# Expert table preparation: index compare from a broadcast copy, table clearing and mask cast moved into the attention stage

## The edit

The indices are loaded once more, as a copy of all 4096 on each of the 128 partitions (2 MB into SBUF, ahead of the load of x in the same queue), and one DVE operation compares them with the indices of the partition, on integers and through a strided view. The spreading products on PE and the 32 compares are gone. `earlier`, a scratch array, takes the place of the spread indices. The 17 transfers that clear the table leave `start` and are issued in `attention_wide`, behind the first weight piece that this block loads. The cast of the mask column on DVE, with its wait for the mask's two loads, moves from the head of the DVE program of `attention_wide` into its step 24.

```diff
--- before.py
+++ after.py
@@ -227,6 +227,9 @@
         pool.tensor_tensor(lo, whole, hi.bitcast(FP32), ALU.subtract).then_inc(self.split[kind], 1)
 
 
+MASK_STEP = 24
+
+
 def attention_wide(nc, chip, w, table, ctx_hi, ctx_dram, mask_dram):
 
 
@@ -342,6 +345,8 @@
             for n in range(first_pieces, len(w.pieces)):
                 kind, u, h = w.pieces[n]
                 w.load(sp, n)
+                if n == first_pieces:
+                    table.clear(sp)
                 if kind == "wq" and 1 <= u <= 5:
                     table.clear_rows(sp, 4 * (u - 1) + h)
                 if (kind, h) == ("wq", 0) and u in CONTEXT_AT:
@@ -628,9 +633,10 @@
 
             norm_at = {8 * i + at: (i, part) for i in range(ITEMS_WIDE) if last_unit(i)
                        for part, at in enumerate((16, 20, 21, 22, 23))}
-            dve.wait_ge(s["mask_loaded"], 32)
-            dve.tensor_copy(maskcol[:, :], maskcol8).then_inc(s["maskcol_ready"], 1)
             for t in range(FIRST, WIDE_STEPS + 16):
+                if t == MASK_STEP:
+                    dve.wait_ge(s["mask_loaded"], 32)
+                    dve.tensor_copy(maskcol[:, :], maskcol8).then_inc(s["maskcol_ready"], 1)
                 m = t - 12
                 if 0 <= m < WIDE_STEPS and m // 2 % 2:
                     add_output(m)
@@ -729,16 +735,17 @@
     index, col, row = carve(SETS).bitcast(INT32), carve(SETS).bitcast(INT32), carve(SETS).bitcast(INT32)
     indexf, colf, rowf, dest = carve(SETS), carve(SETS), carve(SETS), carve(SETS)
     before = carve(SETS)
-    earlier = big[:, 4096:4096 + SETS * P].rearrange("p (i s) -> p i s", i=SETS)
+    spread = c.enter_context(nc.sbuf_tensor("index_spread", [P, NSPARSE], INT32))
+    earlier = spread[:, :].bitcast(FP32).rearrange("p (i s) -> p i s", i=SETS)
     weighted = carve(SETS, EXPERTS)
     gate = carve(SETS, EXPERTS)
     flat = lambda a: a.rearrange("p a b -> p (a b)")
 
     with c:
         s = {n: c.enter_context(nc.semaphore(f"{n}_e")) for n in (
-            "const_loaded", "x_loaded", "zeros_ready", "mix_loaded", "atoms_loaded", "importance_loaded", "index_loaded",
+            "const_loaded", "x_loaded", "mix_loaded", "atoms_loaded", "importance_loaded", "index_loaded", "spread_loaded",
             "mix_max", "mix_exp", "mix_ready", "mixT_ready", "mixT_copied", "deltas_ready", "imp_ready",
-            "imp_exp", "weighted_ready", "index_ready", "row_ready", "same_ready", "sums_ready")}
+            "imp_exp", "weighted_ready", "same_ready", "sums_ready")}
         c.callback(clear_semaphores, nc, list(s.values()))
         block = c.enter_context(nc.Block())
 
@@ -749,11 +756,10 @@
             sp.dma_start(chip.const[:, :], const_dram).then_inc(s["const_loaded"], 16)
             sp.dma_start(importance, importance_dram).then_inc(s["importance_loaded"], 16)
             sp.dma_start(atoms, atoms_dram).then_inc(s["atoms_loaded"], 16)
+            sp.dma_start(spread[:, :], index_dram.partition_broadcast(P)).then_inc(s["spread_loaded"], 16)
             sp.dma_start(chip.x[:, 0:NTILE, :], x_dram.rearrange("b (t p) d -> p (b t) d", p=P)).then_inc(s["x_loaded"], 16)
             for n in range(len(weights.first)):
                 weights.load(sp, n)
-            sp.wait_ge(s["zeros_ready"], 1)
-            t.clear(sp)
             sp.wait_ge(s["x_loaded"], 16)
 
         @block.gpsimd
@@ -779,15 +785,7 @@
                                  start=True, stop=True)
             last.then_inc(s["deltas_ready"], 1)
 
-            pe.wait_ge(s["index_ready"], 1)
-            for n in range(SETS // 4):
-                if n >= 2:
-                    pe.wait_ge(s["same_ready"], 4 * (n - 1))
-                for i in range(4 * n, 4 * n + 4):
-                    last = pe.matmul(chip.bank[3 + n % 2][:, P * (i % 4):P * (i % 4 + 1)],
-                                     indexf[:, i:i + 1].to_broadcast([P, P]), chip.ident, start=True, stop=True)
-                last.then_inc(s["row_ready"], 1)
-            pe.wait_ge(s["same_ready"], SETS)
+            pe.wait_ge(s["same_ready"], 1)
             pe.wait_ge(s["weighted_ready"], 1)
             for i in range(SETS):
                 last = pe.matmul(chip.bank[5][:, EXPERTS * i:EXPERTS * (i + 1)], same[:, i, :], weighted[:, i, :],
@@ -804,7 +802,7 @@
 
         @block.vector
         def _(dve):
-            dve.memset(zero, 0.0).then_inc(s["zeros_ready"], 1)
+            dve.memset(zero, 0.0)
             dve.memset(chip.x[:, NTILE:, :], 0.0)
 
             dve.wait_ge(s["mix_loaded"], 16)
@@ -820,7 +818,7 @@
             dve.tensor_copy(indexf, index)
             dve.tensor_scalar(col, index, DIM - 1, None, ALU.bitwise_and)
             dve.tensor_scalar(row, index, DIM.bit_length() - 1, None, ALU.logical_shift_right)
-            dve.drain().then_inc(s["index_ready"], 1)
+            dve.drain()
             dve.tensor_copy(colf, col)
             dve.tensor_copy(rowf, row)
             dve.drain()
@@ -833,15 +831,12 @@
             dve.drain()
             dve.reciprocal(flat(gate), flat(gate))
             dve.drain()
+            dve.wait_ge(s["spread_loaded"], 16)
+            dve.tensor_tensor(same, spread[:, :].rearrange("p (s i) -> p i s", i=SETS),
+                              index.unsqueeze(2).to_broadcast([P, SETS, P]), ALU.is_equal).then_inc(s["same_ready"], 1)
             dve.wait_ge(s["deltas_ready"], 1)
             dve.tensor_tensor(flat(weighted), chip.bank[2][:, 0:SETS * EXPERTS], flat(gate), ALU.mult)\
                .then_inc(s["weighted_ready"], 1)
-
-            for i in range(SETS):
-                if i % 4 == 0:
-                    dve.wait_ge(s["row_ready"], i // 4 + 1)
-                dve.tensor_scalar(same[:, i, :], chip.bank[3 + i // 4 % 2][:, P * (i % 4):P * (i % 4 + 1)],
-                                  indexf[:, i:i + 1], None, ALU.is_equal).then_inc(s["same_ready"], 1)
             dve.drain()
             dve.tensor_tensor(earlier, same, chip.const[:, C_BEFORE:C_BEFORE + P].unsqueeze(1)
                               .to_broadcast([P, SETS, P]), ALU.mult)
```

## The computation

```python
def _L0_ffn_ref(x, gate_w, W, atoms, expert_atom_weights, importance, mask_idx):
    ...
    deltas = jax.nn.softmax(expert_atom_weights, axis=-1) @ atoms
    weighted = deltas * jax.nn.sigmoid(importance)
    rows = mask_idx // H
    cols = mask_idx % H
    vals = jnp.einsum('tk,tks->ts', rw, weighted[top_idx])
    xg = xt[:, cols]
    contrib = jax.ops.segment_sum((xg * vals).T, rows, num_segments=H)
    out = xt @ W.T + contrib.T
...
x = _layernorm(x + _L0_attn_ref(x, ...), axis=-1)
x = _layernorm(x + _L0_xattn_ref(x, ctx_1024, mask_BxS2_bf1, ...), axis=-1)
x = _layernorm(x + _L0_ffn_ref(x, ..., L0_ffn_mask_idx), axis=-1)
...
```

## Baseline

| what | value |
|---|---|
| time, median of 3 runs | 3619.62 us (3618.91 to 3626.66) |
| the profiled execution: its time, its span | 3627.23 us, 3625.4 us |
| PE busy share of the span | 91% |
| PE busy from 0 to 20, 20 to 40, 40 to 60, 60 to 80, 80 to 100 us | 10.38, 18.41, 12.54, 13.68, 17.41 us |
| granted TensorE clock in the same stretches | 1.00, 1.00, 0.54, 0.59, 0.85 |
| share of the DMA engines in the same stretches | 0.87, 0.92, 0.78, 0.07, 0.00 |
| PE busy from 150 to 300 us | 150.00 us |
| GpSimd busy from 40 to 100 us | 0.00 us |
| L846, DVE product over 128 x 4096 fp32, one operation | 4.43 us |
| L787, the 64 records of PE that spread the indices, start and length | 27.47 us, 10.91 us |

### Profiler output for the unedited kernel

How to read it: one execution, slowest core, us unless ns; L and a number is a source line. 1 busy time by engine, 2 the same in 40 slices (tenths; PEclk the granted TensorE clock), 3 DMA queues, 4 the chain that set the end, 5 groups by cost and what they waited for, 6 DMA issues and landing times. The chain is left out here.

```text
span 3625.4 us, 54519 instructions
## 1 busy us (share of the span) xinstructions
PE 3284.1 (91%) x19769; PEld 2516.2 (69%) x19770; DVE 1941.2 (54%) x4740; ACT 1329.4 (37%) x2944; POOL 771.4 (21%) x845
## 2 busy tenths in 40 slices
PE   6999999999999999976976899999999867999995
PEld 6888988887888888853434556555555445787774
DVE  3555665567666766642144445555666554444445
ACT  0444434443444444432112434444555452122120
POOL 1333322222222112124142333342222000000000
PEclk7999989999999999998987999999999878999998
DMA  5211211111111001024341000000000011000001
GB/s 192 54 54 54 54 53 30 36 36 30 30 36 36 24 24 30 12 105 144 134 139 36 3 2 3 17 16 16 8 5 5 2 47 36 12 12 12 23 12 46
DMA packets 110616, 146.80 MB, mean 40 GB/s; under 512 B 23712, under 2 KB 72864, under 8 KB 109288
## 3 DMA queue, kind: packets, MB, share of 16 engines
q1 hardware_dynamic: 95904, 110.80, 9.5%
q0 software_dynamic: 14480, 32.91, 3.0%
HBM read 100.55 MB, written 42.08 MB: 39 GB/s over the span
## 5 line engine op out<-in xcount | busy, mean ns | idle before, releaser
L554 ACT ACTIVATE probs_w<-probs_w,low_w 128x256 f32<-128x256 f32 (+1 forms) x512 | 242.9, 475 | 589.2 <-DVE low_w L599 589.2
L1896 DVE TENSOR_REDUCE mx_n<-bank 128x6 f32<-128x768 f32 (+1 forms) x256 | 279.7, 1093 | 177.3 <-PE bank L1692 112.8
L1823 ACT ACTIVATE probsT_n<-bank 128x768 f32<-128x768 f32 (+1 forms) x256 | 235.6, 920 | 288.3 <-PE bank L1704 288.1
L572 DVE TENSOR_TENSOR probsT_lo_w<-bank,probsT_hi_w 128x384 fp32r<-128x384 f32 (+1 forms) x256 | 159.7, 624 | 124.8 <-ACT probsT_hi_w L537 123.8
L518 PE MATMUL bank<-wo_hi_w,oT_hi_w 128*128 128x512 f32 x512 | 211.5, 413 | 2.1 <-issue 2.1
L518 PE MATMUL bank<-wo_lo_w,oT_hi_w 128*128 128x512 f32 x512 | 204.4, 399 | 0.0
L518 PE MATMUL bank<-wo_hi_w,oT_lo_w 128*128 128x512 f32 x512 | 204.4, 399 | 0.0
L582 DVE TENSOR_SCALAR probs_w<-probs_w,inv_w 128x256 f32<-128x256 f32 (+1 forms) x512 | 188.0, 410 | 20.8 <-issue 0.9
L225 POOL CAST wo_hi_w<-staging_w 128x512 fp32r<-128x512 f32 x64 | 40.0, 624 | 640.9 <-PE bank L518 640.9
L1704 PEld LDWEIGHTS bank<-qT_n,kT_n 50*128 50x128 f32 x1024 | 81.1, 195 | 120.2 <-issue 79.6
L450 PE MATMUL bank<-xT_lo_w,wq_hi_w 128*128 128x512 f32 x512 | 162.1, 398 | 0.0
(11 more groups left out here) (362 smaller groups left out, 8191.1 us busy)
## 6 DMA issues: line engine op xcount, KB each, us to landing
expert_rows<-ctxT_hi_w SPq DMA_DIRECT2D x20, 512.0 KB, 4.4
work_m<-expert_rows SPq DMA_DIRECT2D x40, 256.0 KB, 2.6
expert_products<-work_m POOLq DMA_DIRECT2D x40, 256.0 KB, 2.6
staging_w<-in_L_attn_Wq SPq DMA_DIRECT2D x32, 256.0 KB, 2.9
expert_table<-ctxT_hi_w SPq DMA_DIRECT2D x16, 512.0 KB, 5.5
staging_w<-in_L_attn_Wo SPq DMA_DIRECT2D x32, 256.0 KB, 2.6
staging_w<-in_L_xattn_Wq SPq DMA_DIRECT2D x32, 256.0 KB, 2.7
staging_w<-in_L_xattn_Wo SPq DMA_DIRECT2D x32, 256.0 KB, 2.6
```

What stands on the lines that cost most here:

```text
L554: last = act.activation(pr, pr, ACT.Exp, bias=low[:, n % ROUNDS_OF_PROBS, tile:tile + 1], scale=-1.0, accum_out=den[:, n % ROUNDS_OF_PROBS ...
L572: return dve.tensor_tensor(dst, src, hi.bitcast(FP32), ALU.subtract)
L1823: act.activation(probsT[:, turn_ % SLOT_PAIRS, :, 0:cols], scoreT[:, :, 0:cols], ACT.Exp, scale=SCALE)\
L1896: dve.tensor_reduce(to.rearrange("p t h -> p h t"), seen, AX.X, ALU.max).then_inc(s["scores_read"], 1)
```

## Forecast, written ahead of the run

The change acts in the first 60 us, where no engine is full; PE is full from 150 us on. A block end 7.7 us earlier plus 4.1 us of mask wait, about 12 us, gave 3608 us, range 3600 to 3616.

## On the chip

Run time stayed within half a per cent, down by 0.29%.

| | before | after |
|---|---|---|
| time, median of 12 runs of each | 3625.98 us (3614.44 to 3631.46) | 3613.72 us (3605.82 to 3619.38) |
| ratio | | 0.9971, 95% interval 0.9961 to 0.9981 |
| span of the profiled execution | 3625.4 us | 3612.5 us |

The account below looks back on a forecast made before the run.

Parts of the forecast that it names:

- a first block that ends 7.7 us earlier: First block: its end moves from 51.93 us to about 44.2, 7.7 us earlier.
- a wait that goes: Head of the attention: without the mask wait DVE goes on at 55.3 instead of 59.40 us, 4.1 us more.
- a PE too full behind 150 us to lose it: From 150 us on: PE is full, so the shift of about 12 us should reach the end.
- GpSimd's weight pieces: End of the first block: GpSimd's last weight piece moves from 36.68 to about 44.2 us, later than 40.3.
- 7.5 us for the 2 MB copy: Load queue, first block: the copy delays x and the weight pieces by 7.5 us, upper bound 10.5.
- chain of PE and DVE: First block: products with `same` start near 28.0 us, take 11.9, and the chain ends near 40.3 instead of 51.93.
- The compare was priced at 4.4 us: DVE, first block: one compare from the transferred copy takes about 4.4 us, like L846 of the same size (4.43).
- all of DVE's 12.78 us of idle time: DVE, first block: 12.78 us idle ahead of the weighted values, room for one compare of about 4.4 us.
- The way to slower: Attention's first steps: the clearing's 18.4 us of transfers hold them up, 6 us slower, 3626 us; slower had chance 0.06.

## Looking back

### Why the prediction was right, and where single steps missed

**The cause.** The kernel became 0.29% faster (ratio 0.9971, interval 0.9961 to 0.9981; 12.3 us by the medians), because the attention starts working 12.2 us earlier: its first subtraction on DVE stands at 47.28 us instead of 59.48. 8.0 us of this are the first block, which ends at 43.90 us instead of 51.93, as PE's 64 products with `same` no longer wait until 39.60 us for the spreading of the indices. 4.1 us are the wait for the mask's loads at the head of the attention: moving the mask cast alone shortened the stretch from the block's end to the first subtraction from 7.55 to 3.45 us, and the time to 0.9981 (0.9972 to 0.9991). The shorter block was not run without the moved mask cast: by the medians the changed kernel is 5.1 us faster than the one with the mask cast alone, beside the 8.0 us of the traces, and the intervals leave room for both.

**That the gains would add, and reach the end.** The forecast was a first block that ends 7.7 us earlier, a wait that goes (4.1 us), 12 us in sum, and a PE too full behind 150 us to lose it. The sum held: the first masking of scores starts 12.0 us earlier, and the medians of the time differ by 12.3 us (6.9 to 14.1 by the interval). In the two profiled executions the distance is 11.6 us at the last masking of the self-attention, at about 790 us, and 12.9 us at the end, which is partly luck: with the mask cast alone moved, the lead of one execution grew from 4.6 us at the first masking to 15.6 at the end. The reason given, a full PE, was read too widely. PE is full from 150 to 300 us, but from 1850 to 2300 us it was busy 367 of 450 us in the kernel before. There the order of the blocks, each of which begins when the one before has ended, can carry the shift; no run tests it. The forecast was 3608 us, 11.6 under a time before of 3619.62; with 12 runs of each the kernel before has a median of 3625.98 us, and the changed one 3613.72.

**What the move of the clearing is worth.** The forecast moved the end of the block to GpSimd without saying what the clearing would have done there. With the clearing alone moved, the time stayed (0.9996, 0.9985 to 1.0006) and the block ended at 51.83 us. With the whole change made except that the clearing stayed in the first block, the time was that of before as well (0.9999, 0.9988 to 1.001): the computing engines were done at 44.0 us, and the queue's issues of the clearing went on until 56.69. This also answers another rival, that the changed kernel is faster by its higher mean granted clock (0.949, the median of its runs, against 0.944 before): with the clearing left in the first block it was 0.950, and nothing was gained. So the move is no gain of its own, it is the condition under which the shorter chain counts: the engine that issues the transfers has to end its program, too, before the next block begins.

**What ends the block now.** The forecast said GpSimd's weight pieces, at about 44.2 us, with 7.5 us for the 2 MB copy ahead of them in the queue. The end was 43.90, but the step is made of two: the copy delays the first piece by 5.7 us (its cast starts at 30.96 instead of 25.23 us), and that cast takes 2.10 us instead of 0.61. The copy's price was put too high, and the 1.5 us on GpSimd were not foreseen; that the two errors nearly cancel (7.2 us against 7.5) is luck. Loading the copy a second time moved the first cast by another 5.1 us and the block's end by 3.6 us, while the chain of PE and DVE stayed at 42.55 us.

**The steps that missed.** The compare was priced at 4.4 us, like a product of the same size on fp32, and took 7.06 us, from 18.40 to 25.46. It cost nothing, because the weighted values come at 28.07 us. But the forecast counted on all of DVE's 12.78 us of idle time and gave no time for the copy to land: it landed at about 18.4 us, and of the 9.25 us then left the compare took 7.06. The chain of PE and DVE was forecast to end at 40.3 us and ended at 42.47, as the 64 products took 13.79 us instead of 11.86; in four other executions they took 10.65, 11.28, 13.79 and 13.79 us, the short ones in the kernels that spread the indices on PE. The records of PE show where the difference lies. In the kernel before, right behind the spreading, 19 products fall into the 2 us from 40 to 42 at a granted clock of 0.95, and 29 into the 6 us from 44 to 50 at 0.50. In the changed kernel 49 fall into the 10 us from 30 to 40: the slow pace of the 0.50, though the granted clock is recorded as 1.00. Why the first products are fast behind the spreading is not shown. It cost nothing here, as 1.4 us were left until GpSimd ends the block.

**The way to slower.** It was that the clearing, 18.4 us of transfers, would hold up the attention's first steps. It did not: the first subtraction, the first masking and the first output product (118.9 us instead of 130.9) all moved by 12.0 to 12.2 us, though the clearing ran beside the first steps, and up to 110 us GpSimd's only wait in the attention is for PE to release a buffer (57.5 us), not for a load. From the first subtraction to the first masking it took 33.0, 34.3 and 34.7 us in three kernels without the clearing beside it, and 34.4, 34.5 and 35.4 us in three with it: at most 2.4 us between any two, not 18.4.

### What to carry to other kernels

Where blocks end in a barrier, list the end of every engine and of the queue's own program: shortening the longest gains only down to the next one (here PE and DVE at 51.9 us, the queue's clearing at 56.7 once it stands behind the copy, GpSimd at 43.9). A change that measures nothing alone can be the condition for another one, so parts of a change are tested both alone and taken out. A wait for data that is first used far later (by GpSimd at 683.6 us in the kernel before) belongs at its use; at the head of a block it cost 4.1 us, as nothing covered it there. A gain of 12 us in 3600 shows in a pair of traces only close behind the change; what is left at the end is a matter of the medians of many runs.

### What the runs showed of the hardware

DVE and GpSimd hold each other up. In the changed kernel the cast on GpSimd that began at 30.96 us, under DVE's product of two SBUF arrays (28.17 to 32.59 us), ended 0.47 us after it and took 2.10 us; with the copy loaded a second time it began at 36.07 us, under DVE's reduction, and took 0.61. The other way round, five small operations on DVE in the changed kernel grew while GpSimd was busy, each ending within 0.05 us of a GpSimd instruction, as here:

```profile
38.85 1.26 POOL L227 TENSOR_TENSOR wq_lo_w<-staging_w,wq_hi_w 128x512 fp32r<-128x512 f32 x1
38.88 1.28 DVE L851 TENSOR_TENSOR expert_work<-expert_work 128x32 f32<-128x32 f32 x1
```

Before the change the same product of 128 x 32, with GpSimd idle, took 0.19 us. The Trainium skill, SBUF — State Buffer, "Who interferes with whom", has a DVE instruction with two SBUF inputs contend with a GpSimd instruction that reads SBUF, the issue order deciding who blocks, and lets a reduction go free; both casts agree, and so does the product of 128 x 32, which began 0.03 us behind GpSimd's.

The compare took 7.06 us over 4096 columns, 1.72 ns per column, and DVE's fp32 product of the same size, on operands that lie contiguous in runs of at least 128, 4.42 us, 1.08 ns. The compare reads its 2 MB copy with a step of 32 words and both inputs are integers; no run here separates the two. The Trainium skill, Vector Engine (DVE) Microarchitecture Reference, "Measured stream behaviour on trn2", lists 1.73 ns per column for one source that hops 4 KiB at every element, against 1.054 for contiguous ones, and 2.50 for both sources stepping 24 words. The step here is 32 words on one source, so the nearness of 1.72 to the first of these is a hint at the step, not a proof.

The pace of PE at the head of the attention is not told by the granted clock alone. In the changed kernel the granted clock reads 1.00 from 46 to 54 us and from 54 to 57 us, and four transposes took 1.11 us in the first stretch and 0.66 in the second (timeline):

```profile
48.03 1.11 PE L415 MATMUL bank<-const,x_all 128*128 128x128 f32 x4 [1.41 <-DVE xT_lo_w L577]
...
54.41 0.66 PE L415 MATMUL bank<-const,x_all 128*128 128x128 f32 x4 [0.93 <-DVE kT_lo_w L577]
```

In the kernel before, the same two groups took 1.11 and 0.66 us at 60.22 and 66.61 us, 12.2 us later, with 0.50 and 1.00 granted, the lower and the upper level of the clock. So in these two executions the pattern of slow and fast stretches moved along with the start, and the shift was neither eaten nor enlarged by it. It does not always: with the clearing alone moved, the second group, at 66.47 us, took 1.12 us.
